# A graph layer's node table: the three sums side by side and added in one reduction, node loads gated by the scatters' semaphore, 32 chunks held instead of 40

## What was changed

A row of the table now has the two sums of the later scatters in fields 0 and 1, the early sum in 2, x in 3 and x minus its mean in 4. On chip each row gets a place of six fields: the load or gather fills five, and one reduction over fields 0 to 2 writes field 5 beside field 4, which the transpose takes together. The node load therefore writes pieces of 1,280 bytes with gaps of 256 between them. SyncE's wait before a node load is now on the semaphore that the scatters raise as they land, for the same number of steps, not on GpSimd's own `landed`. The larger places leave room for 32 held chunks. Data and operations are otherwise the same.

```diff
-HELD = 40
+HELD = 32
-    ROW = 5 * F
+    ROW, PLACE = 5 * F, 6 * F
...
-        return table[0:P * COLS, :].rearrange("(p j) w -> p j w", p=P)[:, bass.ds(k * J, J), 0:3 * F]
+        return table[0:P * COLS, :].rearrange("(p j) w -> p j w", p=P)[:, bass.ds(k * J, J), 2 * F:5 * F]
...
-        edge_rows = sb("edge_rows", [P, 4 * G * ROW])
-        node_rows = sb("node_rows", [P, 4 * J * ROW])
+        edge_rows = sb("edge_rows", [P, 4 * G * PLACE])
+        node_rows = sb("node_rows", [P, 4 * J * PLACE])
...
             def nodes_step(i, off, stores=True, gated=True):
                 if gated:
-                    sp.wait_ge(chain[2]["landed"], at(i, off + 2 - LAG)[0])
+                    sp.wait_ge(chain[2]["scatter"], 16 * G * at(i, off + 2 - LAG)[0])
...
-                    sp.dma_start(nin[(off - AHEAD) % 4][0:rows(k), :], nodes_of(table, k)).then_inc(
+                    sp.dma_start(v3(nin[(off - AHEAD) % 4][0:rows(k), :], PLACE)[:, :, 0:ROW],
+                                 v3(nodes_of(table, k), ROW)).then_inc(
                         node_in[(off - AHEAD) % 4], 16)
...
-                        xg[off % 4][0:n, g * ROW:(g + 1) * ROW], None, table[:, :],
+                        xg[off % 4][0:n, g * PLACE:g * PLACE + ROW], None, table[:, :],
...
-                                               rows_in[0:n, c * ROW + F:c * ROW + 3 * F], ident[0:n, 0:n])
+                                               rows_in[0:n, c * PLACE + 4 * F:(c + 1) * PLACE], ident[0:n, 0:n])
...
-                nc.vector.tensor_tensor(v[:, :, 3 * F:4 * F], v[:, :, 3 * F:4 * F], v[:, :, 4 * F:5 * F],
-                                        ALU.add).then_inc(S[pre + "summed"], 1)
-                dve.wait_ge(S[pre + "summed"], k + 1)
-                nc.vector.tensor_tensor(v[:, :, 2 * F:3 * F], v[:, :, 2 * F:3 * F], v[:, :, 3 * F:4 * F],
+                nc.vector.tensor_reduce(v[:, :, 5 * F:6 * F],
+                                        v[:, :, 0:3 * F].rearrange("p j (s f) -> p j f s", f=F), AX_X,
                                         ALU.add).then_inc(S[pre + "added"], 1)
```

More of the change, by code:

```diff
@@ L115, in x_place @@
         if is_tail(k):
-            return table[P * COLS:N, :].rearrange("(p j) w -> p j w", p=REST)[:, :, 0:3 * F]
-        return table[0:P * COLS, :].rearrange("(p j) w -> p j w", p=P)[:, bass.ds(k * J, J), 0:3 * F]
+            return table[P * COLS:N, :].rearrange("(p j) w -> p j w", p=REST)[:, :, 2 * F:5 * F]
+        return table[0:P * COLS, :].rearrange("(p j) w -> p j w", p=P)[:, bass.ds(k * J, J), 2 * F:5 * F]
     def last_size(f):
@@ L196, in build @@
         assert ZW + 4 * (TL + 1) + G * P <= HELD * JF - 7 * G * F
-        xg, nin = views(edge_rows, 4, G * ROW), views(node_rows, 4, J * ROW)
+        xg, nin = views(edge_rows, 4, G * PLACE), views(node_rows, 4, J * PLACE)
         x1n = views(node_out, 4, JF)
@@ L243, in build @@
             "attr_high attr_left attr_mid attr_split msg_high msg_left msg_mid msg_split "
-            "e_summed n_summed e_added n_added turned turn_sb hid hid_sb y res "
+            "e_added n_added turned turn_sb hid hid_sb y res "
             "e_sq e_sqsum e_std e_rstd e_x1 "
@@ L315, in clear_sums @@
                 n = RP // ZEROED
-                place = table.rearrange("(p r) w -> p r w", p=P)[:, bass.ds(piece * n, n), 3 * F:5 * F]
+                place = table.rearrange("(p r) w -> p r w", p=P)[:, bass.ds(piece * n, n), 0:2 * F]
                 sp.dma_start(place, zeros[:, 0:2 * F].unsqueeze(1).to_broadcast([P, n, 2 * F])).then_inc(
@@ L404, in _ @@
                 sp.wait_ge(chain[1]["scatter"], 16 * G * (n + 1))
-            sp.dma_start(table[N:NT, :].rearrange("(p r) w -> p r w", p=32)[:, :, 0:3 * F],
+            sp.dma_start(table[N:NT, :].rearrange("(p r) w -> p r w", p=32)[:, :, 2 * F:5 * F],
                          zeros[0:32, 0:3 * F].unsqueeze(1).to_broadcast([32, (NT - N) // 32, 3 * F])).then_inc(
@@ L636, in centre_x @@
                 for j in range(J):
-                    last = nc.scalar.activation(x_b[h][0:n, 3 * j * F:(3 * j + 1) * F],
-                                                x_b[h][0:n, (3 * j + 1) * F:(3 * j + 2) * F], ACT.Identity,
+                    last = nc.scalar.activation(x_b[h][0:n, (3 * j + 1) * F:(3 * j + 2) * F],
+                                                x_b[h][0:n, (3 * j + 2) * F:(3 * j + 3) * F], ACT.Identity,
                                                 bias=mean_x[h][0:n, j:j + 1])
@@ L853, in turn @@
                     pe.wait_ge(S["n_added"], k + 1)
-                    rows_in = nin[off % 4][:, (q - 1) * G * ROW:q * G * ROW]
+                    rows_in = nin[off % 4][:, (q - 1) * G * PLACE:q * G * PLACE]
                 if q < 2:
@@ L1024, in compare @@
                 nc.vector.tensor_scalar(out=target[c][off % 4][:, 0:t], in0=where, scalar1=5.0 if late else 1.0,
-                                        scalar2=3.0 + c if late else 0.0, op0=ALU.mult, op1=ALU.add).then_inc(sm["target"], 1)
+                                        scalar2=float(c) if late else 0.0, op0=ALU.mult, op1=ALU.add).then_inc(sm["target"], 1)
             def split(name, value, rest, i, off):
@@ L1048, in make_rows @@
                 reuse(dve, x_stored[h], 16 * m)
-                nc.vector.tensor_reduce(row[:, :, F:2 * F], x_in[h][0:n, :, :].rearrange("p s (j f) -> p j f s", f=F),
+                nc.vector.tensor_reduce(row[:, :, 2 * F:3 * F], x_in[h][0:n, :, :].rearrange("p s (j f) -> p j f s", f=F),
                                         AX_X, ALU.add).then_inc(S["x_made"], 1)
-                nc.vector.tensor_reduce(row[:, :, 2 * F:3 * F],
+                nc.vector.tensor_reduce(row[:, :, 0:F],
                                         early_in[h][0:n, :, :].rearrange("p s (j f) -> p j f s", f=F),
@@ L1055, in make_rows @@
                 dve.wait_ge(S["x_made"], k + 1)
-                nc.vector.tensor_reduce(total_x[h][0:n, :], row[:, :, F:2 * F], AX_X, ALU.add).then_inc(S["x_tot"], 1)
+                nc.vector.tensor_reduce(total_x[h][0:n, :], row[:, :, 2 * F:3 * F], AX_X, ALU.add).then_inc(S["x_tot"], 1)
                 dve.wait_ge(S["x_tot"], k + 1)
@@ L1096, in add_sums @@
                     dve.wait_ge(got[off % 4], 16 * G * (i + off // 4) + 16 * tiles(k))
-                    v = v3(xg[off % 4][:, 0:tiles(k) * ROW], ROW)
+                    v = v3(xg[off % 4][:, 0:tiles(k) * PLACE], PLACE)
                 else:
                     dve.wait_ge(node_in[off % 4], 16 * (i + off // 4 + 1))
-                    v = v3(nin[off % 4][0:rows(k), :], ROW)
-                nc.vector.tensor_tensor(v[:, :, 3 * F:4 * F], v[:, :, 3 * F:4 * F], v[:, :, 4 * F:5 * F],
-                                        ALU.add).then_inc(S[pre + "summed"], 1)
-                dve.wait_ge(S[pre + "summed"], k + 1)
-                nc.vector.tensor_tensor(v[:, :, 2 * F:3 * F], v[:, :, 2 * F:3 * F], v[:, :, 3 * F:4 * F],
+                    v = v3(nin[off % 4][0:rows(k), :], PLACE)
+                nc.vector.tensor_reduce(v[:, :, 5 * F:6 * F],
+                                        v[:, :, 0:3 * F].rearrange("p j (s f) -> p j f s", f=F), AX_X,
                                         ALU.add).then_inc(S[pre + "added"], 1)
@@ L1113, in add_residual @@
                 else:
-                    tile = nin[off % 4][:, (q - 1) * G * ROW:q * G * ROW]
+                    tile = nin[off % 4][:, (q - 1) * G * PLACE:q * G * PLACE]
                     place = dev["n_"][:, (q - 1) * G * F:q * G * F]
@@ L1118, in add_residual @@
                 nc.vector.tensor_tensor(v3(place[0:n, 0:c * F]), v3(y_ps[v][0:n, 0:c * F]),
-                                        v3(tile[0:n, 0:c * ROW], ROW)[:, :, 0:F], ALU.add).then_inc(S["res"], 1)
+                                        v3(tile[0:n, 0:c * PLACE], PLACE)[:, :, 3 * F:4 * F], ALU.add).then_inc(S["res"], 1)
             def size(pre, k):
```

## What the kernel has to compute

```python
# x: 100000 x 64; 50000 edges, src and dst (dst sorted); edge_attr 50000 x 64
agg = zeros.at[src].add(edge_attr).at[dst].add(edge_attr)
h = relu(concatenate([x, agg], axis=1) @ W1 + b1)          # W1: 128 x 128
x = layernorm(x + h @ W2 + b2)
# second layer, four heads of 16
q, k, v = (x_heads @ Wq, x_heads @ Wk, x_heads @ Wv)
alpha = (q[dst] * k[dst]).sum(-1) / sqrt(16) * (edge_weight_n2 * edge_weight)
out = segment_sum(alpha * v[dst], src)
x = layernorm(x + out)
```

## Where the time went without the edit

| | |
|---|---|
| median of 3 runs | 3094.88 us (3094.6 to 3104.51) |
| profiled execution, time | 3094.39 us |
| profiled execution, span | 3092.6 us |
| POOL (GpSimd) busy | 2346.9 us, 76% |
| DVE (VectorE) busy | 1966.4 us, 64% |
| PE (TensorE) busy | 1542.6 us, 50% |
| ACT (ScalarE) busy | 936.7 us, 30% |
| DMA | 674.63 MB, mean 218 GB/s |

### Profiler output for the unedited kernel

One profiled execution on the slowest core, in us unless ns is written; L12 is line 12 of the kernel. 1 busy time (PEld: TensorE's weight loads), 2 busy tenths in 40 slices (PEclk: granted clock), 3 DMA queues, 4 the chain that ended last, 5 costly groups with the idle time before them and its releaser, 6 DMA issues. The chain is left out here.

```text
span 3092.6 us, 50612 instructions
## 1 busy us (share of the span) xinstructions
PE 1542.6 (50%) x14858; PEld 1228.2 (40%) x14858; DVE 1966.4 (64%) x5367; ACT 936.7 (30%) x2650; POOL 2346.9 (76%) x1623
## 2 busy tenths in 40 slices
PE   1243333333233333333248787887777877788200
PEld 1133333333222222232236565655555665566100
DVE  2254444444778878887737676676766676667766
ACT  0000000000233323332224444444444444444432
POOL 0478888888888878888867778777777777777644
PEclk8555555555555655555568888898988889889655
DMA  9869988754999999999966666666777777777699
GB/s 382 294 150 197 196 189 189 178 80 63 228 265 269 265 275 268 266 267 283 270 183 169 185 186 187 187 188 181 194 200 203 208 196 194 204 205 193 207 341 341
DMA packets 537993, 674.63 MB, mean 218 GB/s; under 512 B 193630, under 2 KB 409838, under 8 KB 525450
## 3 DMA queue, kind: packets, MB, share of 16 engines
q1 hardware_dynamic: 337468, 520.07, 51.1%
q0 software_dynamic: 187680, 102.54, 25.6%
q10 hardware_dynamic: 12802, 51.56, 4.1%
HBM read 355.24 MB, written 318.75 MB: 218 GB/s over the span
## 5 line engine op out<-in xcount | busy, mean ns | idle before, releaser
L519 POOL DMA_INDIRECT acc<-pay,targets x391 | 632.1, 1617 | 169.8 <-issue 149.0
L555 POOL DMA_INDIRECT edge_rows<-table,gidx x391 | 389.0, 995 | 126.6 <-issue 117.1
L519 POOL DMA_INDIRECT table<-pay,targets x263 | 409.6, 1558 | 85.9 <-issue 79.2
L519 POOL DMA_INDIRECT table<-held,targetd x263 | 409.1, 1555 | 81.0 <-issue 71.8
L817 PE MATMUL pair<-parts,sames 128*128 128x64 bf16 x5856 | 273.8, 216 | 323.6 <-issue 252.0
L817 PEld LDWEIGHTS pair<-parts,sames 128*128 128x128 bf16 x5856 | 253.7, 114 | 358.3 <-issue 344.2
L808 PE MATMUL pair<-ident,cols 128*128 128x128 f32 x391 | 106.1, 425 | 572.0 <-ACT cols L608 572.0
L871 PE MATMUL pair<-xaT,w 128*128 128x512 f32 x588 | 352.4, 685 | 0.7 <-ACT xaT L669 0.7
L881 PE MATMUL pair<-w2c,hT 128*128 128x64 f32 x2350 | 334.3, 292 | 1.8 <-ACT hT L677 1.7
L881 PEld LDWEIGHTS pair<-w2c,hT 128*128 128x128 f32 x2350 | 328.3, 216 | 4.1 <-ACT hT L677 2.6
L808 PEld LDWEIGHTS pair<-ident,cols 128*128 128x128 f32 x391 | 68.2, 213 | 585.9 <-ACT cols L608 454.2
(11 more groups left out here) (112 smaller groups left out, 3511.3 us busy)
## 6 DMA issues: line engine op xcount, KB each, us to landing
node_rows<-table SPq DMA_DIRECT2D x97, 1280.0 KB, 6.3
table<-node_rows SPq DMA_DIRECT2D x97, 768.0 KB
table<-held SPq DMA_DIRECT2D x24, 2112.0 KB, 9.8
same_kept<-sames SPq DMA_DIRECT2D x97, 320.0 KB, 4.9
sames<-same_kept SPq DMA_DIRECT2D x97, 320.0 KB
early_s<-held ACTq DMA_DIRECT2D x1, 25344.0 KB, 68.2
acc<-held SPq DMA_DIRECT2D x22, 1152.0 KB
node_rows<-in_x SPq DMA_DIRECT2D x97, 256.0 KB, 2.8
```

What stands on the lines that cost most here:

```text
L519: nc.gpsimd.indirect_dma_start(dest[:, :], bass.IndirectOffsetOnAxis(ap=target[c][off % 4][:, g:g + 1], axis=0), pay[c][off % 4][:, g * F: ...
L555: nc.gpsimd.indirect_dma_start(xg[off % 4][0:n, g * ROW:(g + 1) * ROW], None, table[:, :], bass.IndirectOffsetOnAxis(ap=gidx[off % 4][0:n, ...
```

## Measured

Change in run time: +0.45%.

The changed kernel takes 3115.23 us (median of 7 runs, 3109.13 to 3122.4) against 3095.07 us before (7 runs, 3094.6 to 3104.51). The ratio is 1.0045, 95% interval [1.003, 1.006]: slower by half a per cent. The medians differ by 20 us, the ratio says 14 us: the seven runs before lie in two groups, 3094.6 to 3095.07 us and 3098.84 to 3104.51 us, and their median is in the lower one. The loss is therefore given as 14 to 20 us.

A forecast was written before the change was run, and what follows sets the result against it. The prediction took the edge and node stage as bound by GpSimd's scatters and gathers plus waiting on the gather-to-indices chain, the last stage by DMA. It summed 3095 - 20 + 7 = 3082 us, between 3055 and 3122.

The forecast's parts named there:

- the term of 20 us off for a shorter chain: Edge and node stage: sooner gathers shorten the chain, winning two thirds of 92 steps x 0.35 us, 20 us less.
- VectorE pays 0.5 us a step, and its 220 us of idle time hide most of it: Edge and node stage: reductions cost VectorE 0.5 us a step more than additions, mostly hidden in idle time before gathered rows.
- The gather's landing gets 1 to 3 us shorter, because the load starts 1.5 to 4 us earlier and in small pieces: Edge and node stage: the earlier node load in 1,280-byte pieces shares engines better, taking 1 to 3 us off the chain's gather.
- GpSimd loses 0.35 us a step by waiting, and two thirds of it can be won: 20 us: Edge and node stage: GpSimd is busy 12.9 of 13.2 us a step; two thirds of 0.35 us waiting over 92 steps saved.
- The last stage takes 7 us more with eight chunks fewer held: Last stage, DMA-bound: four more chunks load both operands, at about 4.8 us a chunk against about 3.1 us, 7 us more.
- The other side: Edge and node stage: load delays gathers, VectorE's 0.5 us enters the chain; with last stage's 7 us, 3130 us; slower 0.26.

## Looking back

### Why the prediction was wrong

The main cause of the measured 14 to 20 us: the reduction over three fields is longer than the two additions that it replaces (1.90 + 1.03 us a step against 1.38 + 0.85 us), and it stands in a loop of two steps, from a step's last gather over VectorE and ScalarE to the indices that let GpSimd go on. With the additions put back alone the kernel took 0.998 of the time before instead of 1.0045, 20 us less; with the node load's old wait put back too, the same swap was worth 12.4 us. With the node reduction done twice the stage grew by half of the added work, 87 of 187 us.

The step that failed is the term of 20 us off for a shorter chain. It was made of two readings, a gather that lands sooner and VectorE's longer work counted as nearly nothing. The first was worth 1 us (3097.73 against 3098.69 us, with additions), the second cost 12 to 20 us.

- **VectorE pays 0.5 us a step, and its 220 us of idle time hide most of it.** The price was 0.71 us: 1.90 us where 1.76 was forecast, 1.03 us where it was 0.95. The idle time took up a part: with the reduction VectorE waited 269 us for gathered rows and with the additions put back alone 314 us. But it was no free slack, and the sum put the rest at nothing. VectorE idled because it waited for a gather which GpSimd could issue only after VectorE had finished earlier work. The prediction itself had described this chain in its first paragraph, and then counted VectorE's own part of it as hidden. Of the 70 us of added work (98 x 0.71) 16 us appeared in the stage.
- **The gather's landing gets 1 to 3 us shorter, because the load starts 1.5 to 4 us earlier and in small pieces.** The start was right: counted from the last scatter's start, the load went out at 3.4 us instead of 6.6 us (medians). The landing was not. Before, the load went out ahead of the step's last gather in 26 steps, and there VectorE took up the gathered rows 6.5 us after that gather's start (median); in the 67 steps in which the load went out behind it, VectorE did so after 3.6 us. Now the load goes out 2.3 us ahead of the last gather in nearly every step, and VectorE begins 6.3 us after it; it waits in 94 of 97 steps instead of 59. So the earlier load made the landing longer in most steps; with additions the load's wait alone moved the same median from 4.4 to 6.4 us. It hardly showed in the time: with the old wait put back alone the ratio fell from 1.0045 to 1.0022, with overlapping intervals, and with additions it made no difference. Why the longer landing costs nothing there was not found.
- **GpSimd loses 0.35 us a step by waiting, and two thirds of it can be won: 20 us.** Reading the bound from 4 x 1.92 + 4 x 1.30 us took the scatters' mean duration for a constant. It wasn't: with reductions it fell from 1,617 to 1,571 ns. With the gathers' 15 ns each that gave back about 0.2 us in each loop, 0.1 us a step. So 0.64 us more on VectorE's and ScalarE's part of a loop of two steps is not 0.32 us a step but an estimated 0.2; measured were 0.17.
- **The last stage takes 7 us more with eight chunks fewer held** (four in the prediction's count, since the last stage takes two at a time). By the trace it was 2 us. The kernel before with only that change came out at 1.0011 [0.9993, 1.0028] with 6.3 us more in the last stage of its trace. The size stays open between 2 and 6 us.
- **The other side.** It was given as 3130 us, by VectorE's longer work entering the chain together with gathers that are delayed. Both happened, and only the first was seen to cost time. The time lay inside the range, on the side that the prediction had held less likely.

What stays open: the changed layout with both other parts undone took 3098.69 us and the kernel before with 32 held chunks 3106.69 us on the same chip. The new layout may be worth some microseconds, but the runs of the two overlap (up to 3106.77, from 3100.72 us). Whether the reduction could be taken out of the loop was not settled: moved to the end of VectorE's step it made TensorE wait 4 us in each step, and the kernel took 3599.79 us. One way out was not tried: in the program the index conversion uses no result of VectorE. It is only the last instruction of ScalarE's step, behind the square root of the node rows' sums, for which ScalarE waits; placed earlier it might open the loop.

### What to carry to other kernels

Before idle time of an engine is counted as slack, follow the wait round: if the thing waited for was released by the same engine some steps earlier, the idle time belongs to a loop. Where the loop bounds the stage, each microsecond added in it costs a microsecond a step divided by the number of steps that the loop spans. The trace gives that number, and doubling one operation confirms it (87 us for 187 us added, in a loop of two steps). A higher idle time alone says little: here it rose because a load moved, and fell with the longer work. Fewer instructions are no gain by themselves: price the merged one by its own access pattern, and look before moving it at who else waits for its result.

### What the runs showed of the hardware

The time of a reduction for each input depended on its pattern. Contiguous sums took 0.411 us for 256 inputs and 0.678 us for 512, 1.04 ns an input; sums over three fields 256 bytes apart took 1.031 us for 768 and 1.903 us for 1,536, 1.135 ns an input. The Trainium skill, "Vector Engine (DVE) Microarchitecture Reference", section "Measured stream behaviour on trn2", under "Rate slope and fixed cost", gives 1.0417 ns for each column at the basic rate; the contiguous pair agrees, the three-field one is 9% above it.

GpSimd's scatters were longer while VectorE added two operands from on-chip memory. In the kernel before, a scatter beside the node rows' additions took 1.80 us:

```profile
2201.90 1.80 POOL L519 DMA_INDIRECT acc<-pay,targets  x1 [0.30 <-issue]
2202.18 0.68 DVE L1101 TENSOR_TENSOR node_rows<-node_rows 128x512 f32<-128x512 f32 x1
2202.90 0.69 DVE L1104 TENSOR_TENSOR node_rows<-node_rows 128x512 f32<-128x512 f32 x1
...
2204.00 1.55 POOL L519 DMA_INDIRECT acc<-pay,targets  x1 [0.30 <-issue]
```

In the changed kernel scatters beside the reductions took 1.55 and 1.56 us:

```profile
2205.31 1.56 POOL L521 DMA_INDIRECT acc<-pay,targets  x1 [0.30 <-issue]
2205.55 1.03 DVE L1104 TENSOR_REDUCE edge_rows<-edge_rows 128x256 f32<-128x768 f32 x1 [2.62 <-DMA edge_rows<-table,gidx]
2206.51 1.90 DVE L1104 TENSOR_REDUCE node_rows<-node_rows 128x512 f32<-128x1536 f32 x1
2207.18 1.55 POOL L521 DMA_INDIRECT acc<-pay,targets  x1 [0.30 <-issue]
```

The means (1600 to 2900 us) went with the operation in every run: 1,612 to 1,621 ns with additions, 1,571 to 1,575 ns with reductions. The Trainium skill, "GPSIMD Engine Reference", section "Specifications", says that GpSimd shares its interfaces to on-chip memory with VectorE and that they contend when a VectorE instruction has two inputs there. These traces agree.
